# Building the first unit's attention operands on chip, and placing later batches' statistics among the maxima

## The edit

- The operands of unit 0 (batch 0, first half, group 0) no longer go through DRAM. Weight columns are repeated (wdir) so that a projection directly yields the stacked rows; ScalarE reads each such tile twice (high part with a sign per row; low part with a scale), and VectorE (j = 0) or GpSimd (j = 1) adds the two. There are six such tiles (kd, qd), each one projection.
- The ordinary projections of batch 0 (k, q, v) and the transpose of W_con become tiles too: of 13 tiles, 4 come before the first maximum and 9 between the maxima of steps 0 to 5. GpSimd does the splits and the v bias.
- x of batch 0 is loaded in two halves with their own statistics; the pads are filled by ScalarE from a column of ones; 14 products of the identity are issued at TensorE's start; eight bias columns are made by one-row products.
- The statistics of batches 1 to 3 follow single reductions from steps 13, 30 and 94 on; GpSimd normalises at steps 21, 47 and 111. Batch 1's pieces move to steps 27 to 43.

```diff
-FIRST_PIECE_STEPS = tuple(LEAD + s for s in (2, 4, 6, 10, 12, 14, 18, 20))
+FIRST_PIECE_STEPS = (14, 16, 18, 21, 23, 25, 27, 30)
+START_TILES = (("kd", 0, 0), ("qd", 0, 0), ("kd", 0, 1), ("k", 0), ("k", 1), ("kd", 1, 0), ("qd", 1, 0), ("q", 0),
+               ("kd", 1, 1), ("v", 0), ("v", 1), ("q", 1), ("w",))
+START_PLACES = (None, None, None, None, (0, 0), (0, 1), (1, 0), (1, 1), (2, 0), (3, 0), (3, 1), (4, 1), (5, 1))
+STATS_AT = (None, LEAD, 30, 94)
+START_SLOTS = (0, 2, 4, 0, 1, 6, 8, 2, 10, 3, 4, 5, None)
+WARM = 14
+XN_AT = (None, LEAD + 8, 47, 111)
...
+    for i in range(len(START_TILES)):
+        scores.add(("tile", i), "tile", i + 1)
     for c in range(LEAD):
         pair(c)
-        piece(c)
...
+        scratch = [pr[:, n // 2, n % 2, :] for n in range(12)]
...
-            sp.dma_start(x_all[:, 0:KT, :], x[0].rearrange("(t p) e -> p t e", p=P)).then_inc(x_loaded[0], 16)
+            for k in range(2):
+                sp.dma_start(x_all[:, 4 * k:4 * k + 4, :], x[0, k * QH:(k + 1) * QH].rearrange("(t p) e -> p t e", p=P)
+                             ).then_inc(x_half_loaded[k], 16)
+            sp.dma_start(brow[:, :], b_qkv.rearrange("(o n) -> o n", o=1)).then_inc(w_attn_loaded, 16)
             sp.dma_start(wqkv[:, :], w_qkv).then_inc(w_attn_loaded, 16)
-            sp.dma_start(brow[:, :], b_qkv.rearrange("(o n) -> o n", o=1)).then_inc(w_attn_loaded, 16)
             sp.dma_start(bv[:, :], b_qkv[2 * E:].partition_broadcast(P)).then_inc(w_attn_loaded, 16)
-            sp.wait_ge(x_loaded[0], 16)
+            sp.wait_ge(w_attn_loaded, 16 * N_ATTN_W)
...
-            store_k(0)
-            sp.wait_ge(k_stored, KST)
-            load_k(0, 0)
-            sp.wait_ge(k_loaded[0], LOAD)
-            sp.wait_ge(q_loaded[0], LOAD)
+            sp.wait_ge(part1_ready, 2)
+            store_k_part(0, 0)
+            sp.wait_ge(part2_ready, 2)
+            store_k_part(0, 1)
+            sp.wait_ge(part1_ready, 3)
+            store_q_copy(0, 0, 0)
+            store_q_copy(0, 0, 2)
+            sp.wait_ge(part2_ready, 3)
+            store_q_copy(0, 0, 1)
             load_unit(1)
+            sp.wait_ge(k_loaded[1], LOAD)
+            sp.wait_ge(q_loaded[1], LOAD)
             load_unit(2)
             load_unit(3)
-            store_q(0, 1)
+            sp.wait_ge(part2_ready, 4)
+            for n in range(PARTS + 1):
+                store_q_copy(0, 1, n)
...
+            def finish_tile(i):
+                kind, at = START_TILES[i][0], START_TILES[i][1:]
+                pool.wait_ge(tile_read, i + 1)
+                if kind in ("kd", "qd"):
+                    out = kx[:, 0, 1, at[1] * QH:(at[1] + 1) * QH] if kind == "kd" else qx[:, 0, 1, :]
+                    nc.gpsimd.tensor_tensor(out, scratch[START_SLOTS[i]], scratch[START_SLOTS[i] + 1], ALU.add
+                                            ).then_inc(direct_ready[1], 1)
+                elif kind in ("k", "q"):
+                    w, cs = "qk".index(kind), slice(at[0] * QH, (at[0] + 1) * QH)
+                    nc.gpsimd.tensor_tensor(qkp[:, w, 1, cs], scratch[START_SLOTS[i]], qkp[:, w, 0, cs].bitcast(FP32),
+                                            ALU.subtract).then_inc(part2_ready, 1)
+                elif kind == "v":
+                    pool.wait_ge(vones_ready, 3)
+                    for odd in range(2):
+                        last = nc.gpsimd.tensor_tensor(v_place(0, 4 * at[0], odd), v_values(scratch[START_SLOTS[i]], odd),
+                                                       v_bias(odd), ALU.add)
+                    last.then_inc(v_ready, 1)
+
+            for i in range(3, len(START_TILES) - 1):
+                finish_tile(i)
...
+                if c in XN_AT:
+                    batch_rstd(XN_AT.index(c))
+                    batch_xn(XN_AT.index(c))
...
+            fill_pads(1)
+            act.wait_ge(rows_ready, 4)
+            act.wait_ge(w_attn_loaded, 16 * N_ATTN_W)
+            for w in range(2):
+                for j in range(2):
+                    at = w * E + j * 2 * D
+                    nc.scalar.copy(wdir[:, w, j, :].rearrange("p (s n e) -> p s n e", s=2, e=D)[:, :, 0:4, :],
+                                   wqkv[:, at:at + 2 * D].rearrange("p (s e) -> p s e", s=2).unsqueeze(2)
+                                   .to_broadcast([P, 2, 4, D])).then_inc(rows_made, 1)
+                    nc.scalar.copy(brow_dir[:, w, j, :].rearrange("p (s n e) -> p s n e", s=2, e=D)[:, :, 0:4, :],
+                                   brow[:, at:at + 2 * D].rearrange("p (s e) -> p s e", s=2).unsqueeze(2)
+                                   .to_broadcast([1, 2, 4, D])).then_inc(rows_made, 1)
+                for side in range(2):
+                    nc.scalar.copy(
+                        brow_qk[:, w, :].rearrange("p (e j g s) -> p s g j e", j=2, g=NG, s=2)[:, side],
+                        brow[:, w * E:(w + 1) * E].rearrange("p (g j s e) -> p s g j e", g=NG, j=2, s=2)[:, side]
+                    ).then_inc(rows_made, 1)
...
+            def read_tile(i):
+                kind, at = START_TILES[i][0], START_TILES[i][1:]
+                bank, slot = ps[:, scores.place("tile", i), :], START_SLOTS[i]
+                act.wait_ge(tile_mm, i + 1)
+                if kind in ("kd", "qd"):
+                    w, j = "qk".index(kind[0]), at[0]
+                    nc.scalar.activation(scratch[slot].bitcast(FP32R), bank, ACT.Identity, bias=sbias[:, w, j:j + 1],
+                                         scale=sign[:, w:w + 1])
+                    nc.scalar.activation(scratch[slot + 1], bank, ACT.Identity, bias=lbias[:, w, j:j + 1],
+                                         scale=low[:, w:w + 1]).then_inc(tile_read, 1)
+                elif kind in ("k", "q"):
+                    w, cs = "qk".index(kind), slice(at[0] * QH, (at[0] + 1) * QH)
+                    if slot < 6:
+                        act.wait_ge(direct_ready[0], slot // 2 + 1)
+                    nc.scalar.activation(qkp[:, w, 0, cs], bank, ACT.Identity, bias=cols[:, 4 + w:5 + w]
+                                         ).then_inc(part1_ready, 1)
+                    nc.scalar.activation(scratch[slot], bank, ACT.Identity, bias=cols[:, 4 + w:5 + w]
+                                         ).then_inc(tile_read, 1)
+                elif kind == "v":
+                    act.wait_ge(direct_ready[0], slot // 2 + 1)
+                    nc.scalar.copy(scratch[slot], bank).then_inc(tile_read, 1)
+                else:
+                    nc.scalar.copy(dn_y[:, 1, :], bank).then_inc(tile_read, 1)
+
+            for i in range(len(START_TILES)):
+                read_tile(i)
...
+            fill_pads(2)
+            act.wait_ge(m_part2, 1)
+            for i in range(PARTS):
+                act.dma_start(m_dram[0, i].rearrange("c a r -> a c r"), mparts[:, 0, i, :].bitcast(FP32)
+                              ).then_inc(m_stored, 16)
+            act.wait_ge(m_stored, MLOAD)
+            for side in range(2):
+                act.dma_start(m_rows(0, side), m_of_side(0, side)).then_inc(m_loaded[0], 16)
+            fill_pads(3)
+            act.wait_ge(v_ready, 2)
+            act.wait_ge(part2_ready, 4)
+            act.wait_ge(direct_ready[1], 3)
...
+                dve.wait_ge(rstd_ready, k + 1)
+                for t in range(4 * k, 4 * k + 4):
+                    last = nc.vector.tensor_scalar(xn[:, t, :], x_all[:, t, :], mv[:, 0, t, 0:1],
+                                                   rstd[:, 0, t:t + 1], ALU.subtract, ALU.mult)
+                last.then_inc(xn_ready, 1)
+                if k == 0:
+                    dve.wait_ge(cols_mm, 1)
+                    nc.vector.tensor_copy(cols[:, :], ps[:, 5, 0:8]).then_inc(cols_ready, 1)
+                    dve.wait_ge(cols_ready, 1)
+                    b_dir = cols[:, 0:4].rearrange("p (w j) -> p w j", w=2)
+                    nc.vector.tensor_scalar(low[:, :], sign, -0.5, 0.5, ALU.mult, ALU.add).then_inc(biases_ready, 1)
+                    nc.vector.tensor_tensor(sbias[:, :, :], b_dir, sign.unsqueeze(2).to_broadcast([P, 2, 2]), ALU.mult
+                                            ).then_inc(biases_ready, 1)
+                    dve.wait_ge(biases_ready, 2)
+                    nc.vector.tensor_tensor(lbias[:, :, :], b_dir, low[:, :].unsqueeze(2).to_broadcast([P, 2, 2]),
+                                            ALU.mult).then_inc(biases_ready, 1)
...
+            for i in range(3):
+                kind, j, half = START_TILES[i]
+                place = kx[:, 0, 0, half * QH:(half + 1) * QH] if kind == "kd" else qx[:, 0, 0, :]
+                dve.wait_ge(tile_read, i + 1)
+                nc.vector.tensor_tensor(place, scratch[START_SLOTS[i]], scratch[START_SLOTS[i] + 1], ALU.add
+                                        ).then_inc(direct_ready[0], 1)
+
+            def stats_beside(c, k):
+
+                for b in range(1, B):
+                    n = 2 * (c - STATS_AT[b]) + k
```

(115 more changed lines are left out.)

189 lines of the change are left out of this document (64 added, 125 removed).

## The program it belongs to

```
def attn(x):                       # B=4, N=1024, E=128, H=16, d=8
    qkv = x @ W_qkv + b_qkv
    q, k, v = split and reshape to (B, N, H, d)
    energy = einsum('bqhe,bkhe->bqhk', q, k)
    a = softmax(energy, axis=-1) / sqrt(E)
    return einsum('bihv,bvhd->bihd', a, v).reshape(B, N, E) @ W_out + b_out

x = x + layernorm(attn(layernorm(x)))
x = x + layernorm(ffn(layernorm(x)))
```

## Baseline

| what | before |
| --- | --- |
| median of 3 runs | 792.91 us (792.79 to 794.15) |
| profiled execution | 792.28 us, its span 790.5 us |
| PE (TensorE) busy | 749.2 us, 95% |
| DVE (VectorE) busy | 704.8 us, 89% |
| ACT (ScalarE) busy | 631.1 us, 80% |
| POOL (GpSimd) busy | 275.2 us, 35% |
| chain that ended last, by engine | DVE 56%, PE 32%, POOL 6%, issue 3% |

### One profiled run, no edit

How to read it: one execution, slowest core, us unless ns; L and a number is a source line. 1 busy time by engine, 2 the same in 40 slices (tenths; PEclk the granted TensorE clock), 3 DMA queues, 4 the chain that set the end, 5 groups by cost and what they waited for, 6 DMA issues and landing times.

```text
span 790.5 us, 16804 instructions
## 1 busy us (share of the span) xinstructions
PE 749.2 (95%) x6580; PEld 297.0 (38%) x6580; DVE 704.8 (89%) x950; ACT 631.1 (80%) x1159; POOL 275.2 (35%) x354
## 2 busy tenths in 40 slices
PE   4369999999999999999999999999999999999996
PEld 3123333333333333333333433333333333345774
DVE  6898889999999889999998889999999999776753
ACT  2507888888888888888888888888888888877574
POOL 6601454744344557744301220000000000144674
PEclk9657999999999999999999999999999999999998
DMA  6861011163231102354320000633411110100111
GB/s 173 173 110 56 16 49 44 51 196 83 46 77 44 46 22 69 104 192 94 74 42 7 24 16 25 176 54 73 82 47 55 46 54 6 41 1 10 42 41 55
DMA packets 37958, 51.70 MB, mean 65 GB/s; under 512 B 15475, under 2 KB 24948, under 8 KB 36854
## 3 DMA queue, kind: packets, MB, share of 16 engines
q1 hardware_dynamic: 33490, 39.42, 21.1%
q0 software_dynamic: 2592, 9.44, 3.8%
q10 hardware_dynamic: 1796, 1.76, 0.9%
HBM read 34.35 MB, written 16.25 MB: 64 GB/s over the span
## 4 chain that ended last, share of the span: by engine, by line
DVE 56%; PE 32%; POOL 6%; issue 3%; ACT 2%; DMA 1%; ACTq 0%; POOLq 0%; DVEq 0%
DVE mx L916 53%; PE ps L1177 11%; PE ps L1144 9%; PE ps L1154 5%; PE ps L1198 2%; PE ps L1273 1%; PE ps L1100 1%; POOL x_all L688 1%; POOL x_all L683 1%; DMA q_parts<-qkp 1%; PE ps L1105 1%; DVE xn L976 1%; POOL rs L654 1%; POOL rs L666 1%; POOL rs L644 1%
## 5 line engine op out<-in xcount | busy, mean ns | idle before, releaser
L916 DVE TENSOR_REDUCE mx<-ps 128x2 f32<-128x1024 f32 x512 | 618.1, 1221 | 34.4 <-PE ps L1144 33.8
L796 ACT ACTIVATE pr<-ps 128x512 f32<-128x512 f32 x1024 | 553.3, 597 | 91.9 <-PE ps L1154 37.8
L1144 PE MATMUL ps<-kx,qx 62*128 62x512 f32 x1024 | 380.1, 465 | 22.0 <-DMA qx<-q_parts 11.2
L1154 PE MATMUL ps<-qx,kx 64*128 64x512 f32 x1024 | 373.3, 452 | 0.0
L1177 PE MATMUL ps<-pr,vst 128*18 128x256 f32 (+2 forms) x3968 | 316.5, 391 | 0.2 <-ACT pr L796 0.2
L1144 PEld LDWEIGHTS ps<-kx,qx 62*128 62x128 f32 x1024 | 153.7, 191 | 248.4 <-DVE mx L916 215.1
L1154 PEld LDWEIGHTS ps<-qx,kx 64*128 64x128 f32 x1024 | 149.1, 186 | 14.3 <-ACT pr L796 8.1
L1177 PEld LDWEIGHTS ps<-pr,vst 128*18 128x18 f32 (+1 forms) x3968 | 63.2, 92 | 177.7 <-issue 101.1
L599 POOL CAST mparts<-mt 128x32 fp32r<-128x32 f32 x32 | 6.7, 211 | 319.2 <-DVE mt L931 319.2
L610 POOL TENSOR_TENSOR qkp<-num,share 128x512 f32<-128x512 f32 x8 | 10.2, 1281 | 58.4 <-DMA share<-o_shares 58.4
L541 POOL TENSOR_TENSOR bf_t<-dn_y,wst 128x512 f32<-128x512 f32 x18 | 27.0, 1498 | 0.8
(11 more groups left out here) (112 smaller groups left out, 435.4 us busy)
## 6 DMA issues: line engine op xcount, KB each, us to landing
kx<-k_parts SPq DMA_DIRECT2D x64, 128.0 KB, 4.2
qx<-q_parts SPq DMA_DIRECT2D x124, 64.0 KB, 3.0
q_parts<-qkp SPq DMA_DIRECT2D x21, 256.0 KB, 5.4
wst<-L_ffn_up_weights POOLq DMA_DIRECT2D x9, 512.0 KB, 4.3
wst<-L_ffn_down_weights POOLq DMA_DIRECT2D x9, 512.0 KB, 4.3
k_parts<-qkp SPq DMA_DIRECT2D x8, 512.0 KB, 4.7
o_sums<-osb SPq DMA_DIRECT2D x64, 36.0 KB
x_all<-L_attn_x SPq DMA_DIRECT2D x4, 512.0 KB, 6.2
```

What stands on the lines that cost most here:

```text
L796: nc.scalar.activation(pr[:, 2 * (s % 3) + n // 2, n % 2, :], ps[:, scores.place("s", s, n), :], ACT.Exp).then_inc(exp_done, 1)
L916: nc.vector.tensor_reduce(mx[:, c // STEPS % 2, :, c % STEPS, k], ps[:, MAX_BANKS[maxima.place("max", c, k)], :], AX.X, ALU.max).then_inc( ...
L1144: nc.tensor.matmul(banks[:, side, :], side_rows(qx, SROWS, side)[:, g, j, t * P:(t + 1) * P], side_rows(kx, SROWS, side)[:, g, j, k * 512: ...
L1154: nc.tensor.matmul(ps[:, scores.place("s", s, n), :], side_rows(kx, ROWS, side)[:, g, j, kt * P:(kt + 1) * P], side_rows(qx, ROWS, side)[: ...
```

## Timing with the edit

New time over old: 0.9931, so faster.

The kernel takes 787.8 us (787.34 to 788.52, 4 runs) where it took 793.26 us before (792.79 to 794.15, 4 runs): a ratio of 0.9931, with a 95% interval of 0.9913 to 0.9948. It is faster by 5.5 us; the spans of the two profiled executions differ by 5.0 us (790.5 and 785.5 us).

A forecast was written before the change was run, and what follows sets the result against it. Before the first score the kernel was taken as bound by a DRAM trip, then VectorE; afterwards TensorE has almost no gap. First score 5 us earlier, loop statistics added: 792.9 - 5.0 + 1.5 = 789.4 us; predicted 789.2, range 785 to 793.5.

The forecast's parts named there:

- That the end moves with the first score: From the first score on, TensorE has almost no gap, so the end shifts with it, plus whatever the loop gains.
- First reduction near 21 us: Start-up: transposes and copy end near 15.5 us, three direct tiles take 4.5 us, then an addition; first reduction 11 us earlier.
- Nine tiles between the maxima cost 5 us: Between the first maxima: each 1.03 us tile overruns the slack beside a reduction by 0.7 us, about 5 us for nine.
- Unit 1's late load costs 1 us: Unit 1's q leaves near 30 us, its load may land at 42 us, when step 8 wants it: estimated 1 us.
- The statistics cost the loop 1.5 us: Statistics once hidden in the wait enter the loop on VectorE: 0.5 us charged a batch, 1.5 us in all.
- The strongest way to the other side: Clock at 0.50 before the nine tiles, 2 us each; unit 1's load late; first score no earlier, 796 us; slower given 0.11.

## Looking back

### Why the prediction was right

**The main cause.** The kernel got 5.5 us faster (793.3 to 787.8 us) because unit 0's operands are made on chip: the first reduction starts at 22.9 us in place of 31.9, and TensorE, which has hardly a gap from the first score on, does the same work from there 5 us earlier. With unit 0 put back through DRAM and all else of the change kept, the first reduction was at 33.8 us and the kernel took 795.0 us, 1.0014 of the time before. This needs the second part of the change as well: with the direct operands kept and the later batches' statistics (6.9 us of VectorE) put back in front of the first maximum, the kernel took 793.2 us, 0.9997 of the time before. Neither part alone gains anything; before, the statistics lay in the shadow of the trip through DRAM, and with the trip gone that shadow is gone too.

**That the end moves with the first score: right from the first exp on.** The first score came 6.1 us earlier than before (54.47 for 60.56 us), the first exp only 4.6 (56.90 for 61.48). From there the distance held: the first reduction of a step was 5.06 us earlier than before at step 14, 5.07 at step 46 and 4.96 at the last step, 255.

**First reduction near 21 us: 1.9 us too early.** It came at 22.86 us. The forecast had the second half's transposes and their copy done at 15.5 us; the copy ended at 16.7. It priced a direct tile's projection at 1.03 us, from rows mostly at a granted clock of 1.00 (in the kernel before it rose at 14.6 us); the first one ran at 0.50 (the clock rose at 19.2 us) and took from 15.83 to 17.75 us. The six reads by ScalarE then took 4.35 us, about what was expected, and the last addition 0.7.

**Nine tiles between the maxima cost 5 us: over-sized by more than four times.** They cost 1.16 us. The forecast let each of nine tiles (1.03 us) overrun the slack beside a pair of max matmuls (0.79 us of the 1.13 that a reduction takes) by 0.7 us; its own terms give 9 times 0.7, which is 6.2 and not 5. Two things were wrong. The pair came from rows at 0.50 and the tile from rows at 1.00: when the tiles were made, from 22 to 36 us, the clock was at 1.00, a pair took 0.50 us and a tile 1.12, and a pair with a tile behind it took 1.48 us from start to start, 0.35 more than a reduction. That alone would still make 3.2 us of nine. But only the first five tiles stand behind pairs in a row (21.66 to 29.07 us). Of their 1.76 us, 0.7 was hidden, because the first reduction began 0.7 us after its pair was done (VectorE was still at the last addition). The other four have pairs without a tile between them, and from 29.63 us on the reductions follow each other without a gap.

The kernel after, from 22 to 40 us (length, busy time of PE, PEld, DVE, ACT and POOL, granted clock, DMA share, GB/s):

```profile
22.00:31.00 9.00, 9.00 (x34) 3.61 (x32) 7.99 (x8) 8.14 (x13) 6.62 (x6) 1.00 0.58 159
31.00:40.00 9.00, 6.56 (x32) 3.16 (x31) 9.00 (x9) 5.80 (x7) 4.97 (x6) 0.98 0.69 148
```

**Unit 1's late load costs 1 us: it cost nothing, and another transfer cost more.** Unit 1's operands were there in time: its maxima begin at step 8, and the first reduction of a step was 7.93 us earlier than before from step 6 to step 12. What came late was the return of unit 0's row maxima, which nobody had waited for before. They are sent out 7.9 us earlier than before, while the loads of the next units keep the DMA engines full until about 52 us, as they did before: the engines were busy 1.01 from 45 to 52 us, and storing the rows took 7.1 us where it took 2.6 before on idle engines. That cost 1.85 us at step 13. Behind that same wait ScalarE still had to fill 3.8 us of pads before its first exp, another 1.0 us. With unit 3's load, and the transfers behind it, held back until the rows were in, both waits vanished and the kernel took 785.0 us. With the fill alone moved forward, the first exp's 1.0 us was won back. The forecast had no term for these 2.9 us.

**The statistics cost the loop 1.5 us: they cost at most 0.5.** Against the kernel with the same direct operands and the statistics in front of the first maximum, the change lost 0.5 us from step 16 to the last. Where batch 3's statistics stand (steps 94 to 101) a reduction falls back by 0.4 us against the kernel before and has caught up by step 102.

**The sum, and how much of it was luck.** In microseconds won (+) or lost (-), forecast against measured: start 11 against 9.1, tiles -5 against -1.2, unit 1's load -1 against 0, return of the rows and the fill of pads no term against -2.9, statistics -1.5 against -0.1. The sums are 3.5 and 5.0 (between the two traces). The mechanism was right: what the missing trip wins at the start arrives at the end, less what is added on the way. The closeness of the number (787.8 us against a forecast of 789.2, in a range of 785 to 793.5) was in part luck: losses over-sized by 6.2 us (3.8 of it the tiles) covered 4.8 us that had no term or were too small, the two waits and the late first reduction.

**The strongest way to the other side did not come in the change, and it exists.** That way was the clock at 0.50 while the nine tiles are made, 2 us for each. In the change the clock stood at 1.00 from 19.2 to 39.7 us. But in the run with the statistics in front TensorE stood for 3.5 us before its first maxima, the mean granted clock from 24 to 34 us was 0.83, and a direct tile took 2.04 us in place of 1.12. That is the half-rate tile of the forecast, and it made part of the 4.8 us that this kernel lost.

**What the clock keeps back.** Time won just before the steady loop was only partly kept. With unit 3's load held back the first score came 2.0 us earlier than in the change (52.5 for 54.5 us), but the rise of the clock to 1.00 only 0.7 us earlier (62.9 for 63.6 us): of 2.9 us, 2.1 were left at the end. With the fill moved forward 1.0 us became 0.56, with the rise at 64.2 and 64.1 us. The loss falls between the first reductions of steps 15 and 16. In the five traces with direct operands and spread statistics that stretch took 3.5, 3.7, 4.0, 4.2 and 4.6 us, and 1.1, 1.6, 2.3, 3.1 and 3.9 us of it lay before the rise.

**The identity products at the start gain nothing here.** Without them the kernel took 786.8 us and its first reduction came at 22.9 us as with them. They had the clock at 1.00 from 5.5 to 9.0 us. From 9 to 19 us TensorE ran at the lower rate in both kernels: four transposes at 14.9 us took 1.12 us in both, against 0.66 us at a granted clock of 1.00.

### What to carry to other kernels

When a long wait is taken away from a start-up, list what used to hide in it (statistics, fills, transfers of later units) and find each a new place; here one such piece left in front cost the whole gain. Price small work placed between matmuls with all its terms at one clock, that of its new moment, and count only the places where it stands behind matmul after matmul: what is late there is caught up where nothing stands between. And look for the small round trip through DRAM that now runs into bulk loads: holding back a load that isn't needed for 30 us, with the transfers behind it, was worth 2.8 us more (787.8 to 785.0 us).

### What the runs showed of the hardware

**A GpSimd memset held up tiny VectorE operations for up to 3.4 us.** In all seven traces with the new start, the first VectorE operations on SBUF after the bias columns' copy ended at 13.62 us, whether they began at 10.3, 11.1 or 12.1 us; GpSimd's memset of vst ends at 13.60 us. The kernel after:

```profile
9.66 3.94 POOL L546 MEMSET vst<- 128x4608 f32 x1
...
10.94 0.17 DVE L966 COPY cols<-ps 128x8 f32<-128x8 f32 x1 [1.35 <-PE ps L1191]
11.14 2.48 DVE L969 TENSOR_SCALAR low<-cols 128x2 f32<-128x2 f32 x1
...
13.76 1.11 DVE L961 TENSOR_SCALAR xn<-x_all,mv,rstd 128x128 f32<-128x128 f32 x4
```

An operation of two elements a partition takes 2.48 us (1.56 without the identity products, 3.33 with unit 3's load held back), and the copy out of PSUM beside the same memset 0.17 us. The second half of xn starts at 13.76 us in all of them, which is part of why the first reduction was later than forecast and why an earlier arrival of the bias columns gained nothing. Not every operation is held: in the kernel before, eight BATCH_NORM_STATS2 beside memsets of GpSimd took 0.28 us each, as they do without, but a copy of wqk (128x64) that began at 7.51 us beside another memset (to 8.09 us) took 0.66 us, and the last of these four copies 0.20. The Trainium skill (SBUF — State Buffer, section "SBUF: two separate sides") says that VectorE and GpSimd share one port pair under an exclusive lock: between a GpSimd operation and a VectorE operation in a two-port mode, whichever starts first has the pair for its whole length, and the other fully blocks. The traces agree, by the common end at 13.62 us; which mode an operation was in they don't show, and a memset moved elsewhere was not tried.

**A small transfer on a queue of its own is still slowed by the bulk.** ScalarE's queue carried only 272 packets in the whole kernel, and storing the row maxima through ScalarE's queue took 2.6 us before, with the DMA share at 0.05, 3.1 us at 0.07 (with unit 3's load held back), and 5.9, 7.1, 7.9 and 8.1 us with the engines full (0.96 to 1.03). The 7.1 and the 8.1 are of the same kernel. The Trainium skill (DMA: Bandwidth & Descriptors, section "Queues, rings and completion order") says that each DMA engine takes turns, packet by packet, between the queues that have work; by that rule a queue of its own doesn't remove the wait, and the trace agrees, with 7.1 us against 2.6. What the rows would take on the queue of the loads no run shows.

**The clock stayed at 0.50 through the rest of the lead.** In the kernel after it fell to 0.50 at 39.7 us, when the tiles were done and the maxima ran alone, and stayed there until 63.6 us, 9 us into the scores; from 45 to 52 us TensorE was busy 4.89 of 7 us.

**A granted clock printed as 1.00 can be no record at all.** In the kernel without the identity products the windows print 1.00 for 9 to 19 us, where the trace holds no clock record, and a 128x512 matmul took 1.06 us there, as at a recorded 0.50 in the kernel after; behind the first record (19.5 us) it took 0.59.
